# Other steps and tiles for the last batches' chains, the inverses, the rank listing and the second down weights

### Which function is being tuned?

```python
x = L0_attn_x                                          # (8, 1024, 256)
x = _layernorm(x + _L0_attn_ref(x, ...), axis=-1)
x = _layernorm(x + _L0_ffn_ref(x, ...), axis=-1)

def _L0_attn_ref(x, ...):
    q, k, v = projections of x with biases             # 16 heads of 16
    q, k = _rope(q, sin, cos), _rope(k, sin, cos)
    attn = softmax(q k^T / sqrt(16))
    return (attn v) @ Wo.T + bo

def _L0_ffn_ref(x, ...):                               # all 8192 tokens together
    out0 = _moe_group(x2, router_w0, wg0, wu0, wd0, TOP_K)
    out1 = _moe_group(x2, router_w1, wg1, wu1, wd1, TOP_K)
    return (out0 * TOP_K + out1 * TOP_K) / (TOP_K + TOP_K)

def _moe_group(x2, router_w, wg, wu, wd, top_k):
    scores = softmax(x2 @ router_w)
    expert_weights, expert_indices = top_k(scores, 2)
    # tokens sorted by expert
    ys = (silu(xs @ wg[e]) * (xs @ wu[e])) @ wd[e]
    # weighted by expert_weights, added back at each token
```

### What was edited?

For the second-last batch (the only one that takes the `else` of `chain_at`) the norm starts at step 23 of the next batch instead of 30 and reads each projected tile as it comes; everything from scaling to the listing is two steps earlier. For the batches before it the count, ranks and choices are one step earlier. In the last batch's chain the spreading of the inverted softmax denominators by ScalarE moves from one tile to four, two tiles later, and all from the norm on is two tiles later. Its rank listing starts at tile 51 instead of 46, with one list scatter per tile over 16 tiles instead of two over 8. The second group's down weights 1 to 7 are loaded one per tile from `NT + 4` on instead of together at `NT + 1`.

```diff
     else:
-        at = dict(O=22, norm=30, scale=40, T=42, L=43, x1=42, top2=45, exp=47, route=48, choose=48, marks=49, R=50, ranks=51,
-                  rank_sums=52, choices=54, table=55, E=57)
+        at = dict(O=22, norm=23, scale=38, T=40, L=41, x1=40, top2=43, exp=45, route=46, choose=46, marks=47, R=48, ranks=49,
+                  rank_sums=50, choices=52, table=53, E=55)
...
-    return SPB * (b + 1) + 56 + t, 2
+    return SPB * (b + 1) + 54 + t, 2
...
-DEN_AT, NORM_AT, O_AT, SCALE_AT, T_AT, L_AT, TOP_AT, R_AT = 2, 8, 13, 24, 25, 29, 34, 42
-OWNER_AT, LIST_AT, MARK_AT, STAGE_AT, W1_AT = (56, 66), (46, 84), 39, 31, 84
+DEN_AT, NORM_AT, O_AT, SCALE_AT, T_AT, L_AT, TOP_AT, R_AT = 2, 10, 15, 26, 27, 31, 36, 44
+OWNER_AT, LIST_AT, MARK_AT, STAGE_AT, W1_AT = (58, 68), (51, 84), 41, 33, 84
...
-                    vec.wait_ge(s_adrain, a_no[("O", b, i if chain_at(nb, b)["rate"] == 1 else KC - 1)] + 1)
+                    vec.wait_ge(s_adrain, a_no[("O", b, i)] + 1)
...
-                yield NT + 1
-                sp.wait_ge(s_down, NT)
                 for c in range(1, WCHUNK):
+                    yield NT + DOWN_LAG + c
+                    if c == 1:
+                        sp.wait_ge(s_down, NT)
                     load_down(sp, 1, c)
...
-                    yield LIST_AT[0] + m - KC
+                    yield LIST_AT[0] + 2 * (m - KC)
                     if m == KC:
                         pool.wait_ge(s_rank, RANK_STEPS * (nb - 1) + LAST_RANK_STEPS)
                     scatter(m, 0)
+                    yield LIST_AT[0] + 2 * (m - KC) + 1
                     scatter(m, 1)
...
-                yield DEN_AT + 1
-                spread_inverse(act, b, range(1, H, 2))
+                for i in range(4):
+                    yield DEN_AT + 3 + i
+                    spread_inverse(act, b, range(4 * i + 1, 4 * i + 4, 2))
```

More of the change, by code:

```diff
@@ L111, in chain_at @@
     if b < nb - 2:
-        at = dict(O=22, norm=23, scale=38, T=48, L=50, x1=48, top2=55, exp=67, route=68, choose=69, marks=72, R=76, ranks=77,
-                  rank_sums=78, choices=82)
+        at = dict(O=22, norm=23, scale=38, T=48, L=50, x1=48, top2=55, exp=67, route=68, choose=69, marks=72, R=75, ranks=76,
+                  rank_sums=77, choices=81)
         rate = 1
     else:
-        at = dict(O=22, norm=30, scale=40, T=42, L=43, x1=42, top2=45, exp=47, route=48, choose=48, marks=49, R=50, ranks=51,
-                  rank_sums=52, choices=54, table=55, E=57)
+        at = dict(O=22, norm=23, scale=38, T=40, L=41, x1=40, top2=43, exp=45, route=46, choose=46, marks=47, R=48, ranks=49,
+                  rank_sums=50, choices=52, table=53, E=55)
         rate = 2
```

### What did one profiled run look like?

The page is one execution under the profiler, slowest core; times in us unless marked ns, Lnnn a source line. Parts: engine busy times, 40 slices in busy tenths (PEclk is TensorE's granted clock), DMA queues, the critical chain, the costliest instruction groups (busy, mean ns, idle before and its releaser), DMA issues.

```text
span 2488.0 us, 44339 instructions
## 1 busy us (share of the span) xinstructions
PE 2244.5 (90%) x12537; PEld 1131.1 (45%) x12537; DVE 1771.4 (71%) x3365; ACT 1612.8 (65%) x3612; POOL 1033.1 (42%) x886
## 2 busy tenths in 40 slices
PE   5999999998999999999999999987786989998884
PEld 3433333433433343343343333332664767776653
DVE  4888888889788888888978888862345323346766
ACT  1277777776876877777787687766353435555654
POOL 3121340343444355345344434434455565554442
PEclk6699999999999999999999999998898999999997
DMA  6223532444433643445444364544563565788886
GB/s 172 81 59 80 133 85 65 125 105 120 137 118 89 165 141 88 126 140 127 114 138 126 83 171 144 161 153 145 146 190 121 181 216 178 250 251 274 279 277 213
DMA packets 210346, 371.29 MB, mean 149 GB/s; under 512 B 32512, under 2 KB 150016, under 8 KB 205888
## 3 DMA queue, kind: packets, MB, share of 16 engines
q1 hardware_dynamic: 181784, 291.46, 42.6%
q0 software_dynamic: 27552, 75.40, 8.3%
q10 hardware_dynamic: 776, 1.59, 0.3%
HBM read 204.84 MB, written 135.69 MB: 137 GB/s over the span
## 4 chain that ended last, share of the span: by engine, by line
PE 68%; DVE 17%; DMA 4%; issue 4%; SPq 3%; ACT 2%; another core or an unknown queue 1%; POOL 1%; ACTq 0%; DVEq 0%; POOLq 0%
PE ps_a L931 21%; PE ps_o L949 16%; DVE maxima_sb L1166 11%; PE ps_a L1691 6%; PE ps_b L852 6%; PE ps_b L921 4%; PE ps_b L862 3%; PE ps_b L1713 3%; PE ps_b L1691 3%; PE ps_a L1678 2%; DMA back_sb<-y_dram 2%; PE ps_o L1713 1%; PE ps_b L1700 1%; DMA w_d_sb<-y_dram 1%; DVE w_gu_sb L2012 1%
## 5 line engine op out<-in xcount | busy, mean ns | idle before, releaser
L1166 DVE TENSOR_REDUCE maxima_sb<-ps_a 128x1 f32<-128x1024 f32 x1024 | 1228.4, 1219 | 237.4 <-PE ps_a L931 224.8
L795 ACT ACTIVATE probs_sb<-ps_b 128x512 f32<-128x512 f32 x2013 | 1077.5, 601 | 325.4 <-PE ps_b L921 310.9
L931 PE MATMUL ps_a<-k_stack_sb,q_stack_sb 48*128 48x512 f32 x2048 | 730.2, 454 | 77.0 <-DVE maxima_sb L1166 52.3
L921 PE MATMUL ps_b<-q_stack_sb,k_stack_sb 50*128 50x512 f32 x2013 | 753.7, 454 | 9.1 <-ACT probs_sb L795 8.4
L931 PEld LDWEIGHTS ps_a<-k_stack_sb,q_stack_sb 48*128 48x128 f32 x2048 | 310.5, 190 | 663.1 <-DVE maxima_sb L1166 353.1
L949 PE MATMUL ps_o<-probs_sb,v_sb_sb 128*32 128x512 f32 x4096 | 549.9, 609 | 1.1 <-ACT o_raw_sb L803 0.6
L1548 POOL DMA_INDIRECT y_dram<-y_rows_sb,spot_sb x318 | 310.6, 977 | 336.8 <-ACT y_rows_sb L1613 306.7
L921 PEld LDWEIGHTS ps_b<-q_stack_sb,k_stack_sb 50*128 50x128 f32 x2013 | 311.4, 185 | 82.1 <-ACT probs_sb L795 72.1
L172 POOL DMA_INDIRECT rows_dram<-stage_sb,listed_sb x208 | 201.1, 967 | 327.5 <-PE ps_o L949 304.3
L1691 PE MATMUL ps_a<-w_gu_sb,x_cols_sb 128*128 x848 | 239.3, 406 | 18.1 <-issue 8.4
L403 POOL TENSOR_TENSOR feat_qk_sb<-feat_qk_sb,trig_sb 128x1024 f32<-128x1024 f32 x30 | 71.3, 2375 | 302.6 <-DMA swapped_sb<-feat_qk_sb 291.6
(11 more groups left out here) (243 smaller groups left out, 2374.8 us busy)
## 6 DMA issues: line engine op xcount, KB each, us to landing
x_rows_sb<-rows_dram SPq DMA_DIRECT2D x318, 128.5 KB
back_sb<-y_dram SPq DMA_DIRECT2D x80, 256.0 KB
parts_dram<-parts_q_sb SPq DMA_DIRECT2D x16, 1024.0 KB
parts_dram<-parts_k_sb SPq DMA_DIRECT2D x16, 1024.0 KB
w_gu_sb<-w_gu SPq DMA_DIRECT2D x16, 1024.0 KB
swapped_sb<-feat_qk_sb SPq DMA_DIRECT2D x62, 256.0 KB
q_stack_sb<-parts_dram SPq DMA_DIRECT2D x62, 256.0 KB
k_stack_sb<-parts_dram SPq DMA_DIRECT2D x62, 256.0 KB
```

The costliest lines, as they stand in the source:

```text
L795: act.activation(probs[t % NPR][:, j, :], src[:, :], ACT.Exp, scale=float(DH) ** -0.5).then_inc(s_bdrain, 1)
L921: pe.matmul(out[:, :], k_stack[u % NSTK][lo:lo + XROWS, jj, kc * P:(kc + 1) * P].bitcast(F32R), q_stack[u % NSTK][lo:lo + XROWS, jj, qh * ...
L931: ins = pe.matmul(out[:, kh, :], q_stack[u % NSTK][lo:lo + ROWS, jj, qt * P:(qt + 1) * P].bitcast(F32R), k_stack[u % NSTK][lo:lo + ROWS, j ...
L1166: vec.tensor_reduce(maxima[u % 2][:, 1 - k, i:i + 1], src[:, :, :].rearrange("p a q -> p (a q)"), AX.X, ALU.max).then_inc(s_adrain, 1)
```

### How long did it take before?

| | |
|---|---|
| median of 3 runs | 2489.55 us (2480.01 to 2491.82) |
| the profiled execution | 2489.78 us, span 2488.0 us |
| TensorE busy | 2244.5 us (90%) |
| VectorE busy | 1771.4 us (71%) |
| ScalarE busy | 1612.8 us (65%) |
| GpSimd busy | 1033.1 us (42%) |

### What was predicted before the run?

The prediction took TensorE to bound the kernel, so its idle time in four stretches is end time; terms 5 + 5 + 5 + 11 + 5 = 31 us off 2489.55 us gave 2459 us, range 2446 to 2473 us.

### Faster or slower?

The changed kernel takes 2451.88 us (median of 4 runs, 2449.91 to 2455.07) beside 2489.47 us before (2480.01 to 2491.82): or 37.6 us less. The profiled execution took 2455.07 us.

The account below looks back on a forecast made before the run.

Parts of the forecast that it names:

- The other batches' ranks move one step, off the path: nothing.: Attention, batches before the second-last: their ranks moving one step lies off the path and gains nothing.
- End of attention, the norm's wait, 5 us: End of attention: norm started at step 23 is done before scaling, removing ScalarE's 5.2 us wait; about -5 us.
- The earlier lists shorten the gap to the first tile, 5 us: Behind attention, TensorE idle 15.6 us: lists sent by GpSimd at 1.25 us per scatter start two steps earlier; about -5 us.
- Inverses over four tiles, 5 us: First expert tiles: spreading placed two tiles later over four removes ScalarE's 8.8 us stand, partly covered by tiles; about -5 us.
- Rank listing, 11 us: Last batch's listing: 32 scatters, 40 us, over sixteen tiles of some 31 us; buffers absorb the 9 us shortfall; about -11 us.
- Down weights one per tile, 5 us: Second expert group: seven loads in one burst hold up rows; one per tile they mix with the rows; about -5 us.

### Why was the prediction right, and where its steps were not?

The main cause of the gain is that five stalls of TensorE were removed or shortened at once, none of which was work: 10.3 us inside attention, 7.3 us at its end, 8.7 us in the first eight expert tiles, 4.3 us net around the rank listing (tiles 48 to 75), and 5.5 us ahead of the second expert group. With 0.7 us between attention and the first tile that is 36.8 us in the two traces, whose other stretches together grew by about 2 us; the median fell by 37.6 us, from 2489.47 to 2451.88 us. Made alone on the kernel before, the ranks one step earlier, the end of attention, the spreading of the inverses and the spreading of the down weights lowered the median by 7.1, 7.6, 6.3 and 5.8 us, 26.7 us in sum; the spreading of the rank listing, by traces alone, is worth 5.1 us more. The runs of each of these kernels lie 16 to 22 us apart, so the sum of the parts bears out the order of size and not each microsecond. The forecast was 2459 us in a range of 2446 to 2473 us, with 31 us of gain. It holds, but partly by luck: one step missed the largest gain, two counted too much and two too little.

- **"The other batches' ranks move one step, off the path: nothing."** This is the step that failed most: it was 10.3 us. VectorE's 128x32 instruction that writes `listed` takes 0.18 us when it runs by itself, and took 1.76 to 2.31 us in four of seven batches of the kernel before, each time from just behind the start of GpSimd's 128x1024 rotation to 0.05 us behind its end. VectorE's row maxima, 2.3 us of a step of 2.6 us, feed TensorE with little slack, so behind a stop of 2 us step 22 took 4.8 to 5.3 us instead of 2.6 in three batches, and 3.9 us in the fourth. The fourth batch lost 1.4 us by it; the three lost 2.9 to 3.0 us each, since behind TensorE's idle time the granted clock fell there to 0.50 for 3.4 us. One step earlier the instruction misses the rotation. With that one number changed alone, all seven took 0.18 us and the kernel 2482.77 us beside 2489.83; with that number alone put back in the changed kernel, four were long again, the kernel took 2458.39 us instead of 2451.88, and in its trace, of batches 3 to 7, only the four with a long one were longer, by 1.7 to 6.9 us each. The Trainium skill ("SBUF — State Buffer", section "Who interferes with whom") states that a VectorE instruction with two SBUF inputs contends with a GpSimd instruction that reads SBUF, and that whichever issues first holds the shared pair for the whole instruction. The trace agrees: the instruction has two such inputs and took 2.09 us beside a rotation of 2.37 us, while VectorE's row maxima, which read PSUM, kept their 1.22 us beside the same rotation. The forecast asked only whether the moved chain was on the path of waits; it was not in the chain of waits at all, but as a long instruction on an engine that was.
- **End of attention, the norm's wait, 5 us.** Right in mechanism, 7.3 us in size, 7.2 us of it idle time of TensorE. ScalarE's 5.2 us wait is gone, and with it VectorE's longest wait for router logits, 13.7 us before and 2.3 us after. With the second-last batch's chain and lists alone moved, the same stretch was 8.7 us shorter.
- **The earlier lists shorten the gap to the first tile, 5 us.** Wrong: 19.4 us became 18.7, and 18.6 with the end of attention alone changed. The forecast took GpSimd's issue rate for the bound of the lists, from a misread row: the 8 GpSimd instructions in the 10 us behind attention are 5 scatters, 2 copies and the start of an addition. That scatters which follow each other directly are 1.27 us apart, near the forecast's 1.25, is luck. What holds the lists up between them is the reloading of two stage buffers: GpSimd waited 8.0 us for rows there before and 10.7 us after, so the start, 3.1 us earlier, was nearly all spent in those waits.
- **Inverses over four tiles, 5 us.** Right in mechanism; tiles 0 to 8 took 14.3 us instead of 23.0, a gain of 8.7 us, the step being too small by 3.7 us. ScalarE's wait of 8.8 us for the inverses was covered by the tiles only in small part, as TensorE's idle time in these tiles fell from 7.6 to 0.3 us; the rest of the gain is faster work, with 2.9 us at the lower granted clock instead of 10.3 us. The forecast left out the clock. With this part alone the tiles took 14.8 us.
- **Rank listing, 11 us.** Right that it gains, wrong in size: 15.2 us by tile 58, of which 10.8 us came back by tile 75. The forecast counted 32 scatters at 1.25 us as 40 us and let the row buffers hide the rest. The 16 tiles took 44.0 us, 2.75 us each, where the forecast had 31 us, because GpSimd did not run through: after each run of five or six scatters, 1.26 us apart, it stood about 2 us waiting for ScalarE's rows. With the lists dense again in the changed kernel, tiles 48 to 75 took 75.5 us instead of 70.4, so the spreading is worth 5.1 us and the later chain about nothing there (74.7 us before).
- **Down weights one per tile, 5 us.** Right: 5.5 us, and 5.2 us with the down weights alone changed. The burst had made one tile's rows land 10.9 us after their issue, which cost 5.3 us of TensorE, the rest being covered by rows loaded ahead, and the spread loads fit beside the rows.

So 31 us stands for terms that came to 26.5 us (7.3, 0.7, 8.7, 4.3 and 5.5), and the missing one of 10.3 us more than made up the difference: the total came inside the range by errors that partly cancelled.

### What carries over to other kernels?

Where two engines run side by side, compare the lowest and the highest duration of each small instruction, not its mean: a factor of ten between them, with the long ones ending together with another engine's instruction, names a collision that no chain of waits shows, and one step in the schedule can remove it. A start that is moved earlier gains only if what paces the work afterwards, here two staging buffers, moves too. Sum stalls by how much the fed engine idles in them, as with the burst of weights (5.3 us of TensorE for a 10.9 us landing), and check each term by itself: a right total can hide two wrong terms. Where a short stall costs more than its length, look at the granted clock behind it.

### What did the runs show of the hardware?

- What a collision costs depends on the granted clock behind it. In batches 3 to 7 of eight traces (the kernel before, the changed one and the six of the experiments; 40 batches) the `listed` instruction is short in 21 and long in 19; the clock fell in these batches at no other place than behind such a stop.

| `listed` | time at granted clock 0.50 in the batch | batches | batch, us |
|---|---|---|---|
| 0.18 us | none | 20 | 204.8 to 205.1 |
| 0.18 us, two other collisions | 6.8 us | 1 | 210.1 |
| 1.63 to 2.30 us | none | 6 | 206.2 to 206.8 |
| 1.80 to 2.31 us | 3.4 us | 10 | 207.6 to 208.3 |
| 2.04 and 2.35 us | 6.8 us | 2 | 209.3 and 209.6 |
| 1.77 us | 13.7 us | 1 | 211.8 |

Each long one left TensorE idle for 1.4 to 2.2 us. Idle times of 2.06 and 2.10 us were followed by no fall, and one of 1.56 us by the longest, so the idle time alone does not tell whether the clock falls; what else does was not tested.
- The collision is not bound to `listed`. In the kernel before with only the ranks of the choices moved one step earlier, the two-input instruction on the row maxima's parts took 2.30 us instead of 0.19 beside another GpSimd instruction and ended 0.05 us behind it. Where such a meeting happens depends on small offsets; it may be behind part of the spread of the kernel before (2478.8 to 2502.43 us in 28 runs), which was not tested.
- After five or six indirect scatters that GpSimd issued without a pause, ScalarE stood still until about the last one's landing. In the changed kernel around 1884 us (start, duration, engine; idle before in brackets):

```profile
1883.59 0.28 ACT L1609 ACTIVATE gate_sb<-ps_a 128x128 f32<-128x128 f32 x1 [2.31 <-PE ps_a L1694]
...
1884.15 0.96 POOL L172 DMA_INDIRECT rows_dram<-back_sb,listed_sb  x1 [0.30 <-issue]
1886.45 0.38 ACT L1615 ACTIVATE y_rows_sb<-ps_b 128x256 f32<-128x256 f32 x1 [2.58 <-remote]
...
1887.11 0.96 POOL L1549 DMA_INDIRECT y_dram<-y_rows_sb,spot_sb  x1 [1.99 <-ACT y_rows_sb L1615]
```

ScalarE's copy had its input at 1882 us and its buffer's last scatter had landed at 1871 us, yet it started only 2.30 us behind the last scatter's issue, as that one landed (its semaphore counts from 1886.5 to 1886.9 us). The same picture stands at 1867.8, 1877.2, 1895.8 and 1905.1 us (2.0 to 2.6 us behind the last scatter before each), and twice, for longer, in the kernel before (1888.2 and 1905.9 us). Why a wait that the landings seen in the trace do not explain ends there was not settled, nor that it is what keeps the listing from costing nothing.
